# A two-layer graph network: what the third stage hands to the fourth, rows of h2 instead of two finished products

### Which function is being tuned?

```python
def _layernorm(x, axis=-1, eps=1e-05): ...   # (x - mean) / sqrt(var + eps)

def _L0_gnn_ref(x, edge_index, w1, b1, w2, b2, w3, b3, w4, b4):
    def _gin_conv(x, src, dst, mlp):
        agg = jax.ops.segment_sum(x[src], dst, num_segments=N_NODES)
        return mlp(x + agg)
    mlp1 = lambda h: jax.nn.relu(h @ w1 + b1) @ w2 + b2
    mlp2 = lambda h: jax.nn.relu(h @ w3 + b3) @ w4 + b4
    h = jax.nn.relu(_gin_conv(x, src, dst, mlp1))
    return _gin_conv(h, src, dst, mlp2)

def _L1_gnn_ref(x, src, dst, W_self1, W_neigh1, b1, W_self2, W_neigh2, b2):
    def _sage_conv(x, src, dst, W_self, W_neigh, b):
        summed = jax.ops.segment_sum(x[src], dst, num_segments=N_NODES)
        deg = jax.ops.segment_sum(jnp.ones((src.shape[0],), x.dtype), dst, num_segments=N_NODES)
        h_neigh = jnp.where(deg[:, None] > 0, summed / jnp.maximum(deg, 1.0)[:, None], 0.0)
        return x @ W_self + h_neigh @ W_neigh + b
    h = jax.nn.relu(_sage_conv(x, src, dst, W_self1, W_neigh1, b1))
    return _sage_conv(h, src, dst, W_self2, W_neigh2, b2)

# x (100000, 128) f32; src, dst (50000,), sorted by dst; hidden width 256
h = jnp.maximum(_layernorm(x, axis=-1), 0.0)
x = x + _L0_gnn_ref(h, (src, dst), ...)
h = jnp.maximum(_layernorm(x, axis=-1), 0.0)
x = x + _L1_gnn_ref(h, src, dst, ...)
```

### What was edited?

Stage 3 now forms the first relu of the second layer node-major: for each place the bias c1 enters as a matmul with ones, then six products of 256 columns (self and neighbour weights, three halves each); ScalarE applies the relu and the result is stored as h2_rows, 256 wide. The copies of the indices go from GpSimd to VectorE, and the store of x1 + self product and of z is gone. Stage 4 gathers rows of h2 (256 wide), sums them by destination in two blocks, loads its own rows of h2 and turns them in eight matmuls, splits both into high and low halves, does the twelve products with wo that end in one block of 500 columns, adds the bias, turns the result and adds x1_rows. In the set-up c1 is loaded and split as rows, like b2. Cut to its core:

```diff
     h1_rows = nc.dram_tensor("h1_rows", (N, HID), F32).ap()
     x1_rows = nc.dram_tensor("x1_rows", (N, STATW), F32).ap()
-    z_rows = nc.dram_tensor("z_rows", (N, IN_F), F32).ap()
-    part_rows = nc.dram_tensor("part_rows", (N, IN_F), F32).ap()
+    h2_rows = nc.dram_tensor("h2_rows", (N, HID), F32).ap()
     sum_rows = nc.dram_tensor("sum_rows", (N, HID), F32).ap()
 
...
-        def node_major(out_of, width, wname, hi, lo, bias):
+        def node_major(out_of, parts_of, bias):
 
             for j in range(PLACES):
-                o = out_of(j)
-                if bias is not None:
-                    nc.tensor.matmul(o, ones_r[:, 0:SUB], bias[:, 0:width], start=True, stop=False)
-                at = lambda t, kb: t[:, kb, SUB * j:SUB * (j + 1)]
-                parts = [(at(hi, kb), at(lo, kb), wh[wname][:, kb, 0:width], wl[wname][:, kb, 0:width]) for kb in range(2)]
-                done = product(o, parts, bias is None, True)
+                nc.tensor.matmul(out_of(j), ones_r[:, 0:SUB], bias_r[bias][:], start=True, stop=False)
+                done = product(out_of(j), parts_of(slice(SUB * j, SUB * (j + 1))), False, True)
...
+                psT, psH = [banks[0], banks[1]], [banks[2], banks[3]]
+                x1g, hg = grouped(x1_rows), grouped(h2_rows)
...
-                            sp.wait_ge(s_os, k - 2)
-                            if n + 5 < G:
-                                move(sp, xo[(n - 3) % XR], x1g[k + 5], x_in[(n - 3) % XR])
-                            move(sp, pg[k - 3], os[1 - q], o_out[1 - q])
-                            sp.wait_ge(s_zs, k - 2)
-                            move(sp, zg[k - 3], zs[1 - q], z_out[1 - q])
-                    for q in range(XR):
+                        if n + RING < G:
+                            sp.wait_ge(s_prep, k + 1)
+                            move(sp, xo[n % RING], x1g[k + RING], x_in[n % RING])
+                        if 2 <= n <= G + 1:
+                            sp.wait_ge(s_hs, k - 1)
+                            move(sp, hg[k - 2], hs[q], h_out[q])
+                    for q in range(RING):
...
-                        gathers(pool, bound, win, q, q, table, width, r_in, copied)
-                    steps(pool, step, XR)
+                            gathers(pool, bound, win, k + RING, (n + RING) % IR, table, width, r_in, copied, indices, False)
...
                   with when(dve, edges):
-                    def prepare(k, q, r, x):
-
-                        dve.wait_ge(x_in[x], (k - x) * (MOVED // XR) + MOVED)
+                    def index(k, r):
+                        V.tensor_copy(indices[r][P, 0:win.n], idx_all[P, bass.ds(k * win.n, win.n)]).then_inc(copied, 1)
...
-                        if n >= 3:
-                            dve.wait_ge(s_zs, k - 2)
-                            if n >= 5:
-                                dve.wait_ge(o_out[1 - q], used2(k - 5, 1 - q, MOVED))
-                            V.tensor_tensor(os[1 - q][P], halves[:, 0], xo[(n - 3) % XR][P, :, 0:IN_F], ALU.add).then_inc(s_os, 1)
                         if n < G:
                             dve.wait_ge(s_thi, k + 1)
-                            wait(dve, s_A, k - 1)
+                            wait(dve, s_H, k - 1)
...
-                            prepare(k + 2, q, (n + 2) % RING, (n + 2) % XR)
-                        if 1 <= n <= G:
-                            dve.wait_ge(s_ahi, k)
-                            wait(dve, s_H, k - 2)
-                            V.tensor_tensor(alo[1 - q][:], act_f[1 - q][:], ahi[1 - q][:].bitcast(F32), ALU.subtract).then_inc(s_alo, 1)
+                            if n + RING + 1 < G:
+                                index(k + RING + 1, (n + RING + 1) % IR)
+                            prepare(k + 2, q, (n + 2) % RING)
...
-                        if n >= 3:
-                            act.wait_ge(s_H, k - 2)
-                            if n >= 5:
-                                act.wait_ge(z_out[1 - q], used2(k - 5, 1 - q, MOVED))
-                            A(zs[1 - q][P], halves[:, 1], ACT.Copy).then_inc(s_zs, 1)
+                        if 2 <= n <= G + 1:
+                            act.wait_ge(s_H, k - 1)
+                            if n >= 4:
+                                act.wait_ge(h_out[q], used2(k - 4, q, MOVED))
+                            A(hs[q][P].rearrange("p j f -> p (j f)"), psH[q][P], ACT.Relu).then_inc(s_hs, 1)
                         if n < G:
                             act.wait_ge(s_T, k + 1)
-                            wait(act, s_A, k - 1)
+                            wait(act, s_H, k - 1)
                             A(thi[q][:].rearrange("p b (j c) -> p (b j) c", c=SUB),
                               psT[q][:].rearrange("p (j c) -> p j c", c=COLS)[:, :, 0:SUB], ACT.Relu).then_inc(s_thi, 1)
-                        if 1 <= n <= G:
-                            act.wait_ge(s_A, k)
-                            wait(act, s_H, k - 2)
-                            split_relu(psA, 1 - q, "c1", s_ahi)
...
                         if 1 <= n <= G:
                             pe.wait_ge(s_tlo, k)
-                            wait(pe, s_ahi, k - 1)
-                            feature_major(psA, [("ws1", 0), ("wn1", 0)],
-                                          [(thi[1 - q][:, b, :], tlo[1 - q][:, b, :]) for b in range(2)]).then_inc(s_A, 1)
-                        if 2 <= n <= G + 1:
-                            pe.wait_ge(s_alo, k - 1)
-                            wait(pe, s_os, k - 2)
-                            node_major(lambda j: psH[P, HID * j:HID * (j + 1)], HID, "wo", ahi[q], alo[q], None).then_inc(s_H, 1)
-                    steps(pe, step, XR)
+                            wait(pe, s_hs, k - 2)
+                            node_major(lambda j: psH[1 - q][P, HID * j:HID * (j + 1)],
+                                       lambda at: [(thi[1 - q][:, b, at], tlo[1 - q][:, b, at], wh[w][:, 0, :], wl[w][:, 0, :])
+                                                   for b, w in enumerate(("ws1", "wn1"))], "c1").then_inc(s_H, 1)
...
+                IR = 2 * RING
+                ho = [st(f"{tag}h{q}", [128, PLACES, HID]) for q in range(RING)]
+                xo = [st(f"{tag}x{q}", [128, PLACES, STATW]) for q in range(RING)]
+                yt = [st(f"{tag}yt{q}", [128, PLACES, SUB]) for q in range(2)]
                 os = [st(f"{tag}o{q}", [128, PLACES, IN_F]) for q in range(2)]
...
+                nhi, nlo = ahi, alo
...
+                psO, psN = banks[0], banks[1]
+                psY = [banks[2][:, 512 * q:512 * (q + 1)] for q in range(2)]
+                psX = [banks[3][:, 512 * q:512 * (q + 1)] for q in range(2)]
...
-                            sp.wait_ge(s_os, k)
-                            move(sp, og[k - 1], os[1 - q], o_out[1 - q])
-                            if n + 1 < G:
-                                move(sp, po[1 - q], pg[k + 1], p_in[1 - q])
-                    for q in range(2):
-                        move(sp, po[q], pg[q], p_in[q])
+                        if n + RING < G:
+                            sp.wait_ge(s_O, k + 1)
+                            move(sp, ho[n % RING], hg[k + RING], h_in[n % RING])
+                        if 2 <= n <= G + 1:
+                            sp.wait_ge(s_os, k - 1)
+                            if n + 2 < G:
+                                move(sp, xo[(n + 2) % RING], x1g[k + 2], x_in[(n + 2) % RING])
+                            move(sp, og[k - 2], os[q], o_out[q])
+                    sp.wait_ge(s_zero, 1)
+                    for q in range(RING):
+                        move(sp, ho[q], hg[q], h_in[q])
+                    for q in range(RING):
+                        move(sp, xo[q], x1g[q], x_in[q])
                     steps(sp, step)
...
+                        if n < G:
+                            dve.wait_ge(s_thi, k + 1)
+                            V.tensor_tensor(by_block(tlo[q]), by_bank(psO), by_block(thi[q]).bitcast(F32),
+                                            ALU.subtract).then_inc(s_tlo, 1)
+                        if 2 <= n <= G + 1:
+                            r = (n - 2) % RING
+                            dve.wait_ge(s_X, k - 1)
+                            dve.wait_ge(x_in[r], used4(k - 2, r, MOVED))
+                            if n >= 4:
+                                dve.wait_ge(o_out[q], used2(k - 4, q, MOVED))
+                            V.tensor_tensor(os[q][P], psX[q][P].rearrange("p (j f) -> p j f", f=IN_F), xo[r][P, :, 0:IN_F],
+                                            ALU.add).then_inc(s_os, 1)
                         if n + 2 < G:
-                            wait(dve, s_T, k - 1)
+                            wait(dve, s_N, k - 1)
                             if n + RING + 1 < G:
                                 index(k + RING + 1, (n + RING + 1) % IR)
                             prepare(k + 2, q, (n + 2) % RING)
-                        if 1 <= n <= G:
```

(138 more changed lines are left out.)

34 lines of the change are left out of this document (21 added, 13 removed).

### What did one profiled run look like?

One profiled execution on the slowest core, in us unless ns is written; L12 is line 12 of the kernel. 1 busy time (PEld: TensorE's weight loads), 2 busy tenths in 40 slices (PEclk: granted clock), 3 DMA queues, 4 the chain that ended last, 5 costly groups with the idle time before them and its releaser, 6 DMA issues. The chain is left out here.

```text
span 5120.3 us, 107301 instructions
## 1 busy us (share of the span) xinstructions
PE 4507.6 (88%) x28462; PEld 4157.8 (81%) x28462; DVE 4067.4 (79%) x13517; ACT 3040.8 (59%) x5214; POOL 3335.4 (65%) x3049
## 2 busy tenths in 40 slices
PE   0899999999899999999997999999999966666664
PEld 0899999999788888888887999999999955555553
DVE  5899999999699999999997888888888834444442
ACT  0899999999677777777774555555555521111111
POOL 3777777777566666666664666656656568888885
PEclk9999999999899999999999999999999965555555
DMA  0455555555577777777773444444444444544443
GB/s 21 132 149 153 150 151 151 150 153 149 141 191 193 193 192 192 192 193 192 192 192 101 133 131 134 132 131 134 133 131 134 127 113 136 136 136 136 136 136 102
DMA packets 533045, 751.48 MB, mean 147 GB/s; under 512 B 242893, under 2 KB 252361, under 8 KB 532962
## 3 DMA queue, kind: packets, MB, share of 16 engines
q1 hardware_dynamic: 309902, 617.74, 42.7%
q0 software_dynamic: 221952, 132.80, 12.3%
q10 hardware_dynamic: 1108, 0.01, 0.0%
HBM read 503.32 MB, written 308.00 MB: 158 GB/s over the span
## 5 line engine op out<-in xcount | busy, mean ns | idle before, releaser
L434 PE MATMUL bank<-pick,rows 125*128 125x168 f32 x3600 | 816.7, 375 | 386.8 <-DMA rows<-z_rows,p4e_indices 384.7
L463 POOL DMA_INDIRECT rows<-in_x_dram,idx_ring x600 | 825.7, 1376 | 324.1 <-POOL idx_ring L459 169.1
L434 PEld LDWEIGHTS bank<-pick,rows 125*128 125x128 f32 x3600 | 676.2, 237 | 440.8 <-issue 400.1
L463 POOL DMA_INDIRECT rows<-h_rows,idx_ring x600 | 801.1, 1335 | 324.5 <-POOL idx_ring L459 168.5
L463 POOL DMA_INDIRECT rows<-x_rows,idx_ring x600 | 792.3, 1320 | 324.9 <-POOL idx_ring L459 169.9
L463 POOL DMA_INDIRECT rows<-z_rows,p4e_indices x600 | 765.7, 1276 | 227.5 <-issue 182.6
L407 ACT ACTIVATE act_f<-bank,b_col 128x500 f32<-128x500 f32 x800 | 538.0, 673 | 292.2 <-PE bank L391 292.2
L1179 ACT ACTIVATE p4e_zt<-bank,c_col 128x500 f32<-128x500 f32 x200 | 136.4, 682 | 817.0 <-PE bank L434 817.0
L1163 DVE TENSOR_TENSOR p4e_o<-bank,p4e_p 125x512 f32<-125x512 f32 x200 | 138.4, 692 | 555.0 <-PE bank L1196 555.0
L407 ACT ACTIVATE ahi<-bank,b_col 128x500 fp32r<-128x500 f32 x800 | 540.7, 676 | 0.0
L389 PE MATMUL bank<-tlo,w_hi 128*128 128x500 f32 x1200 | 507.2, 423 | 1.2 <-ACT ahi L407 1.2
(11 more groups left out here) (199 smaller groups left out, 13871.7 us busy)
## 6 DMA issues: line engine op xcount, KB each, us to landing
h_rows<-p1e_h SPq DMA_DIRECT2D x200, 448.0 KB
p2e_h<-h_rows SPq DMA_DIRECT2D x200, 448.0 KB
x_rows<-p2e_x SPq DMA_DIRECT2D x200, 227.5 KB
p3e_x<-x_rows SPq DMA_DIRECT2D x200, 227.5 KB
p1e_x<-in_x_dram SPq DMA_DIRECT2D x200, 224.0 KB
p2e_x<-in_x_dram SPq DMA_DIRECT2D x200, 224.0 KB
part_rows<-p3e_o SPq DMA_DIRECT2D x200, 224.0 KB
z_rows<-p3e_z SPq DMA_DIRECT2D x200, 224.0 KB
```

The lines of the kernel that those rows point to most:

```text
L434: done = nc.tensor.matmul(bank[:, :, win.step * w:win.step * w + win.span], rows_q[P, w, col:col + 128], window_of(win, pick_q, w).rearran ...
L463: nc.gpsimd.indirect_dma_start(out=rows[q][P, w, 0:width], out_offset=None, in_=table, in_offset=bass.IndirectOffsetOnAxis(ap=ring[q_idx][ ...
```

### How fast was the old version?

| | before |
|---|---|
| median of three runs | 5118.41 us |
| the profiled execution's own time, and its span | 5121.99 us, 5120.3 us |
| busy PE, DVE, ACT, POOL | 88%, 79%, 59%, 65% |
| stage 2: first and last result sum (p2e_x) | 1391.1 and 2723.7 us |
| stage 3: first and last sum for part_rows (p3e_o) | 2763.8 and 4122.1 us |
| stage 4: first and last sum for out (p4e_o) | 4142.9 and 5083.4 us |
| the chain that ended last | POOL gathers of z_rows 13%, issue 5% |

### Did it help?

Run time went down by 3.1%.

The kernel took 4958.16 us after the change (median of four runs, 4957.84 to 4959.22) against 5117.66 us before in the same comparison: a ratio of 0.9689, 95% interval 0.9672 to 0.9706. It is 160 us faster.

A forecast was written before the change was run, and what follows sets the result against it. Before, TensorE bounds stage 3 and GpSimd stage 4; after, GpSimd's gathers bound stage 3, and stage 4 was priced from TensorE's work at full clock. -390 + 220 = -170 us, so about 4950 us, range 4880 to 5060 us.

The forecast's parts named there:

- TensorE's work in stage 3 falls to 4.5 us a group, below GpSimd's: Stage 3 after: four turns 0.43 us, three windows 0.75 and 28 products at 0.119 make 4.5 us, less than three gathers.
- GpSimd takes over at 4.85 us, -390 us: Stage 3 after: three gathers of 1.32 us plus issue set 4.85 us a group against 6.8, over 200 groups -390 us.
- Stage 4 takes 5.8 us a group, +220 us: Stage 4 after: TensorE's 5.4 us at full clock plus waiting, taken as 5.8 us against 4.7, over 200 groups +220 us.
- DMA is tight but does not bind: Stage 4 after: DMA needs 5.0 us a group, 0.87 of 5.8 us, tight but not the bound.
- The way to the other side: Stage 4: DMA queues and sum-to-product chain idle TensorE, clock 0.50, 7 us a group, +460 us, 5190 us; chance of slower 0.08.

### Why was the prediction right?

The forecast was 4950 us, faster than before, and 4958 was measured.

**The main cause.** The two stages had different limits, and the change moved work from the one to the other. Before, TensorE bound stage 3 (6.83 us a group) and was 60% busy, at half clock, in stage 4, which three gathers of 1.28 us plus 0.30 us of issue held at 4.73 us a group. After, stage 3 takes 4.73 us, held by three such gathers, and stage 4 takes 5.95 us, held by TensorE. Stage 3 gained 416.8 us and stage 4 lost 243.7. That TensorE bound stage 3 before is shown by the kernel before with 20 of the 24 products with wo left out: 4912.7 us, stage 3 at 5.81. That the gathers held stage 4 before is read from their unbroken pace and from the chain that ended last; no run tests it. That TensorE binds stage 4 after is shown by leaving out four of its twelve products: 4801.3 us, 5.16 us a group. That the gathers bind stage 3 after is shown twice: with one gather instead of three the stage falls to 4.61 us, TensorE's own stream; with the index copies back on GpSimd, and the same bytes moved, it rises to 5.65 us.

**TensorE's work in stage 3 falls to 4.5 us a group, below GpSimd's.** Right. With one gather instead of three it is 4.61 us: the four turns take 0.43 us and the windows 0.74, as estimated, and the 28 products 3.43 instead of 3.33, since the first one behind the windows holds the stream for 0.24 us and not for 0.119. The margin was small: TensorE's 4.61 us lie 0.12 us below the gathers' 4.73.

**GpSimd takes over at 4.85 us, -390 us.** Right in kind, and 0.12 us too high: the estimate took the gathers as long as they were in this stage before (1.32 us), and they came down to 1.277. That is 24 of the 27 us by which the stage gained more than forecast. Why they came down stays open: they took 1.277 in the kernel before with nothing but the copies moved to VectorE, and 1.278 in the kernel after with the copies back on GpSimd. The prediction left the index copies out of its GpSimd sum, which fits a kernel that makes them on VectorE, but did not say that the whole gain hangs on it: with the copies back on GpSimd the kernel took 5138.2 us, 0.4% above the time before the change.

**Stage 4 takes 5.8 us a group, +220 us.** Right in kind and 0.15 us too low. The products took 2.86 us instead of 2.7 (the first one holds the stream for 0.34 us, the others for 0.23), the windows 1.60 instead of 1.5, the turns of the result 0.54 instead of 0.4. The eight turns of rows and the wait for the copy of the result, estimated at 0.8 and 0.3 us, took 0.93 together. With the clock at 1.00, as expected, this makes 5.93 us.

**DMA is tight but does not bind.** Right: the share was 0.83 (0.87 forecast), and halving the gathered bytes left the time at 4956.6 us. It was close all the same: with 0.8 us less of TensorE the share is 1.00.

**The way to the other side: in stage 4 DMA and the chain of high and low halves leave TensorE idle, its clock stays at 0.50, and the kernel takes 5190 us.** It did not come. TensorE is busy for 598 of 600 us at clock 1.00. VectorE ends the low half of a window sum 1.3 us before TensorE needs it (4408.75 against 4410.05 us).

**Left out of the sum: the gap between the stages.** It grew by 17 us. Before, TensorE waited 13.9 us for the first gathered rows; after, it waits 14.2 us for the first own rows and then 8.1 us for the first gathered ones, and the first result comes one group later. That the sum came within 8 us is in part luck: the errors of the two stages against the forecast, -27 and +24 us, nearly cancel, and the 17 us of the gap meet 7 us gained before stage 3's first result and in the tail.

The Trainium skill, Perfetto Trace Analysis, section "Identifying the Most-Contended Engine", holds the busy share of the matmuls to be no good measure of how close a kernel is to what the engine can do. Stage 3 after agrees, if narrowly: the share is 99%, while TensorE's stream needs 4.61 of the 4.73 us. The same section takes the highest occupancy as the sign of the limit. Here the measurement differs: GpSimd limits at 81%, below TensorE and VectorE (88%), since its 0.30 us between gathers do not count as busy.

### What carries over to other kernels?

When stages follow each other, write down for each the time per group of every engine. An engine idle in one stage and limiting in another is the opening: moving its work can pay even if its total grows (TensorE's busy time rose from 4508 to 4694 us here), until the next engine's floor. Then look for that next floor before building: here it was the gathers, and one small copy in their sequence decided between 3% gained and 0.4% lost. A part that gains nothing alone may carry the whole change behind another: the moved copies were worth nothing in the kernel before and 180 us in the kernel after.

### What did the runs show of the hardware?

- In stages 3 and 4 of the kernel after a gather of 125 rows takes GpSimd 1.277 us on average whether a row has 130 or 256 columns, and 1.276 when stage 4 gathers rows of half the width, 128 columns; it follows another after 0.30 us. In the stages where GpSimd made the index copies before the change the means were 1.32 to 1.38 us; the cause was not isolated. The Trainium skill, Perfetto Trace Analysis, section "DMA Instruction — SWDGE (GPSIMD)", has the profile end such an instruction when its last descriptor is written, not when the data have landed. The equal times agree.
- A GpSimd copy of 3 columns that the next gather waits for costs 0.84 us, of which 0.20 are its own.
- With one gather a group instead of three the same VectorE instructions got shorter: the scaling of rows into p3e_hn took 346 ns instead of 406, the forming of pick 362 instead of 420. Why was not tested.
- In stage 4 the DMA share rises faster than the traffic: 0.73 at 194 GB/s with rows of half the width gathered, 0.83 at 216 in the kernel after, 1.00 at 248 with eight products instead of twelve. Between 0.73 and 0.83 the time did not change.
